# Two graph networks on one core: attention vectors centred in the setup, and three groups of instructions put elsewhere in their engines' order

### Which function is being tuned?

```python
# network 0, for each of 3 layers; adj gets the diagonal added
si, sj = x @ attn_w[l, :d], x @ attn_w[l, d:]
scores = si[:, :, None] + sj[:, None, :] + attn_b[l]
scores = jnp.where(scores >= 0, scores, 0.2 * scores)
attn = jax.nn.softmax(jnp.where(mask, scores, -jnp.inf), axis=-1)
agg = jnp.einsum('bij,bjd->bid', attn, x)
h = layernorm(x + agg, g1[l], beta1[l])
ff = jax.nn.gelu(h @ W1[l] + b1[l], approximate=False) @ W2[l] + b2[l]
x = layernorm(h + ff, g2[l], beta2[l])
# network 1
Wh = jnp.matmul(h, W)
e = jnp.where(adj > 0, _leaky((Wh @ a1)[:, :, None] + (Wh @ a2)[:, None, :]), -9e15)
h_prime = jnp.einsum('bij,bjf->bif', jax.nn.softmax(e, axis=1), Wh)
return _leaky(h_prime)
# around them
h = jnp.maximum(_layernorm(x), 0.0); x = x + network0(h, adj)
h = jnp.maximum(_layernorm(x), 0.0); x = x + network1(h, adj)
```

### What does the change do?

Four things change.

- In the setup each attention vector of layers 1 and 2 has its mean taken off, so that the dot products need no correction by the row's mean. `ff_norm` then only multiplies them by the deviation; the bias is added to `s_i` in `neighbour_max`, ahead of its wait for TensorE's row. The two scalings of `s_j` go from the head of `neighbour_max` to its end.
- In late slots all four final exps stand behind gelu 1 and around the two halves of `ff_apply`, and gelu 2 behind them (before, the first two exps stood at the end of the slot before, and gelu 2 ahead of the others). VectorE's two scalings stand behind the scores. TensorE does the products of chunks 0 and 1 and the scores' row ahead of `up` 4, and the products of chunks 2 and 3 behind it; GpSimd does the low part of gelu 2 behind the layer's input. `h_rest` stands inside the loop of `final_bounded`.
- Gelu 6 goes ahead of the input's normalisation and of the mask's copy; GpSimd's `residual_shift` goes behind the low parts 5 and 6.
- `final_mask` of slot 5 goes behind `neighbour_max`, and, where the scores' row does not come directly behind `up_first`, the first residual transposes stand ahead of `up` 2.

```diff
-                down(n, side, layer, 0, s.late[0] if s.late is not None else None, s.masks_in)
+                down(n, side, layer, 0, s.late[0] if s.late is not None else None, s.masks_in, (0,) if not soon else ())
                 down(n, side, layer, 1)
-                if s.attend and s.late is None and (s.layer_a > 0 or s.begins):
+                if s.late is not None:
+                    final_out(s.late[0], acc[s.other], (0, 1), n - 1)
+                if s.attend and (s.layer_a > 0 or s.begins):
                     scores_row(n + 1)
                 up(n, layer, 4)
...
                 if s.late is not None:
-                    final_out(s.late[0], free, (0, 1), n - 1)
-                if s.late is not None:
-                    scores_row(n + 1)
                     final_out(s.late[0], free, (2, 3))
...
                     gelu(n, layer, 1)
-                    gelu(n, layer, 2)
+                    if s.late is None:
+                        gelu(n, layer, 2)
+                    else:
+                        final_exps(s.late[0], (0, 1))
                     if not s.begins:
                         ff_apply(n - 1, other, 0)
                     if s.late is not None:
                         final_exps(s.late[0], (2, 3))
                     if not s.begins:
                         ff_apply(n - 1, other, 1)
+                    if s.late is not None:
+                        gelu(n, layer, 2)
...
                     gelu(n, layer, 5)
+                    gelu(n, layer, 6)
                     if s.prepare is not None:
                         input_apply(s.prepare, s.side)
                     if s.keep is not None:
                         keep_mask(*s.keep)
-                    gelu(n, layer, 6)
...
-                    if s.final is not None:
-                        final_exps(s.final[0], (0, 1))
...
-            def neighbour_max(n, side):
-
-                dve.tensor_scalar(s_j8[:, :], s_j, 1.0 - SLOPE, None, ALU.mult)
-                dve.tensor_scalar(s_j2[:, :], s_j, SLOPE, None, ALU.mult)
+            def neighbour_max(n, side, layer):
+
+                if layer > 0:
+                    dve.tensor_scalar(s_i, s_i, bias_col[:, 0, layer:layer + 1], None, ALU.add)
                 dve.wait_ge(sj_bc.sem, sj_bc.at(n))
...
+                dve.tensor_scalar(s_j8[:, :], s_j, 1.0 - SLOPE, None, ALU.mult)
+                dve.tensor_scalar(s_j2[:, :], s_j, SLOPE, None, ALU.mult).then_inc(sj_scaled.sem, 1)
...
-                    for t in (1, 0):
-                        last = dve.scalar_tensor_tensor(out=raw_dots[:, t, :], in0=mean[:, :],
-                                                        scalar=minus_sum[:, t, layer:layer + 1],
-                                                        in1=raw_dots[:, t, :], op0=ALU.mult, op1=ALU.add)
-                    last.then_inc(dots_ready.sem, 1)
-                    dve.wait_ge(dots_ready.sem, dots_ready.at(turn, 1))
-                    dve.tensor_tensor(raw_dots[:, :, :], raw_dots[:, :, :],
+                    dve.tensor_tensor(s_both[:, :, :], raw_dots[:, :, :],
                                       rstd[:, :].rearrange("p (o c) -> p o c", o=1).broadcast_to([P, 2, NC]),
-                                      ALU.mult).then_inc(dots_ready.sem, 1)
-                    dve.wait_ge(dots_ready.sem, dots_ready.at(turn, 2))
-                    dve.tensor_tensor(s_both[:, :, :], raw_dots[:, :, :],
-                                      bias_col[:, :, layer:layer + 1].broadcast_to([P, 2, NC]),
-                                      ALU.add).then_inc(s_ready.sem, 1)
+                                      ALU.mult).then_inc(s_ready.sem, 1)
...
+                if late is not None:
+                    final_scale(late, 0)
+                    final_scale(late, 1)
...
-                if step is not None:
-                    h_rest(*step)
+                    if step is not None and j == 1:
+                        h_rest(*step)
...
-                    if s.side == 1 and s.layer == LAST:
-                        final_mask(pair * 2 + 1, 1)
-                    neighbour_max(n + 1, other)
+                    neighbour_max(n + 1, other, s.layer_a)
...
                         if s.prepare is not None and s.side == 1:
+                            final_mask(pair * 2 + 1, 1)
                             prepare_masks(s.prepare, 1, (0,))
...
-                    gelu_rest(n, 2)
+                    if s.late is None:
+                        gelu_rest(n, 2)
...
+                    if s.late is not None:
+                        gelu_rest(n, 2)
...
+                    gelu_rest(n, 5)
+                    gelu_rest(n, 6)
                     if s.layer == LAST:
                         residual_shift(pair, s.side)
-                    gelu_rest(n, 5)
-                    gelu_rest(n, 6)
```

More of the change, by code:

```diff
@@ L108, in gnn_program @@
         per_layer = vec_all[:, VECS:VECS + 6 * LAYERS].rearrange("p (k l) -> p k l", l=LAYERS)
-        bias_col, minus_sum = per_layer[:, 0:2, :], per_layer[:, 2:4, :]
+        bias_col, minus_mean = per_layer[:, 0:2, :], per_layer[:, 2:4, :]
         both_col = per_layer[:, 4:6, :].rearrange("p k l -> p (k l)").rearrange("p (l k) -> p l k", l=LAYERS)
@@ L158, in gnn_program @@
         max_ready = sem("max_ready")
+        sj_scaled = sem("sj_scaled")
         row_chain = sem("row_chain", 3)
@@ L185, in gnn_program @@
         ln2_apply = sem("ln2_apply", 2)
-        dots_ready = sem("dots_ready", 2)
         dots_done = [sem(f"dots_done{b}") for b in range(2)]
@@ L228, in gnn_program @@
             weight_loads.append((W2[l].rearrange("(k p) f -> p k f", p=P), w2_hi[:, l], w2_lo[:, l], FC, D))
-        SETUP = 6 * (LAYERS - 1) + 2 * KC
+        SETUP = 8 * (LAYERS - 1) + 2 * KC
         SMALL = 9
@@ L471, in residual, with down @@
                               start=(c % 2 == 0 and k == 0), stop=False, is_transpose=True, skip_group_check=True)
-            def down(n, side, layer, f, rows_of=None, masks_of=None):
+            def down(n, side, layer, f, rows_of=None, masks_of=None, turned=()):
                 by, turn = lo_turn(f)
@@ L484, in down @@
                             pe.wait_ge(mask_ready.sem, mask_ready.at(masks_of, c + 2))
-                        residual(n, side, c)
+                        if c not in turned:
+                            residual(n, side, c)
                     cols = (c % 2) * D
@@ L547, in start_of @@
                 pe.wait_ge(h_act.sem, h_act.at(n))
-                if s.attend and s.layer_a == 0 and not s.begins:
+                soon = s.attend and s.layer_a == 0 and not s.begins
+                if soon:
                     scores_row(n + 1)
+                else:
+                    residual(n, side, 0)
                 up(n, layer, 2)
                 up(n, layer, 3)
-                down(n, side, layer, 0, s.late[0] if s.late is not None else None, s.masks_in)
+                down(n, side, layer, 0, s.late[0] if s.late is not None else None, s.masks_in, (0,) if not soon else ())
                 down(n, side, layer, 1)
-                if s.attend and s.late is None and (s.layer_a > 0 or s.begins):
+                if s.late is not None:
+                    final_out(s.late[0], acc[s.other], (0, 1), n - 1)
+                if s.attend and (s.layer_a > 0 or s.begins):
                     scores_row(n + 1)
@@ L893, in neighbour_max @@
                                          op0=ALU.mult, op1=ALU.subtract).then_inc(row_chain.sem, 1)
+                dve.tensor_scalar(s_j8[:, :], s_j, 1.0 - SLOPE, None, ALU.mult)
+                dve.tensor_scalar(s_j2[:, :], s_j, SLOPE, None, ALU.mult).then_inc(sj_scaled.sem, 1)
             def bounded_scores(n, side, graph_before=None):
+                dve.wait_ge(sj_scaled.sem, sj_scaled.at(n))
                 dve.wait_ge(low_ready.sem, low_ready.at(n))
@@ L974, in ff_norm @@
                     gelu_high(n + 1)
-                if late is not None:
-                    final_scale(late, 0)
                 def half(b):
@@ L998, in ff_norm @@
                 half(1)
-                if late is not None:
-                    final_scale(late, 1)
                 if follows and scores is None:
@@ L1003, in ff_norm @@
                 if scores is not None:
-                    step_next, layer, turn = scores
-                    for t in (1, 0):
-                        last = dve.scalar_tensor_tensor(out=raw_dots[:, t, :], in0=mean[:, :],
-                                                        scalar=minus_sum[:, t, layer:layer + 1],
-                                                        in1=raw_dots[:, t, :], op0=ALU.mult, op1=ALU.add)
-                    last.then_inc(dots_ready.sem, 1)
-                    dve.wait_ge(dots_ready.sem, dots_ready.at(turn, 1))
-                    dve.tensor_tensor(raw_dots[:, :, :], raw_dots[:, :, :],
-                                      rstd[:, :].rearrange("p (o c) -> p o c", o=1).broadcast_to([P, 2, NC]),
```

(24 more changed lines are left out.)

### What did one profiled run look like?

The page is one execution under the profiler, slowest core; times in us unless marked ns, Lnnn a source line. Parts: engine busy times, 40 slices in busy tenths (PEclk is TensorE's granted clock), DMA queues, the critical chain, the costliest instruction groups (busy, mean ns, idle before and its releaser), DMA issues.

```text
span 2124.5 us, 30899 instructions
## 1 busy us (share of the span) xinstructions
PE 1907.7 (90%) x11009; PEld 1618.6 (76%) x11009; DVE 1637.2 (77%) x4980; ACT 1254.6 (59%) x1948; POOL 880.9 (41%) x703
## 2 busy tenths in 40 slices
PE   3888899998998989999899998999899898999995
PEld 2777777787787877778778777777787787777874
DVE  6778887688777887878878688777886678876765
ACT  3555566566666565665665655656556666565662
POOL 2345453335433444333534344433443334533351
PEclk9999999999999999999999999999999999999998
DMA  4000100010000110001100001000100011000100
GB/s 159 21 30 21 60 11 21 1 40 31 11 21 1 40 41 1 21 1 41 40 1 21 11 35 35 1 21 21 50 11 15 7 39 32 11 11 1 31 1 20
DMA packets 40626, 52.34 MB, mean 25 GB/s; under 512 B 2926, under 2 KB 30872, under 8 KB 40472
## 3 DMA queue, kind: packets, MB, share of 16 engines
q1 hardware_dynamic: 40472, 50.37, 7.3%
HBM read 41.97 MB, written 8.39 MB: 24 GB/s over the span
## 4 chain that ended last, share of the span: by engine, by line
PE 42%; DVE 35%; POOL 9%; ACT 8%; issue 7%; DMA 0%; DVEq 0%; POOLq 0%; ACTq 0%
PE acc L423 11%; PE acc L489 9%; PE ps_u L462 7%; PE acc L526 5%; DVE probs L910 4%; POOL columns L1236 4%; PE acc L508 3%; PE ps_t L386 2%; POOL probs L1276 2%; DVE junk L983 2%; DVE probs L1049 2%; DVE columns L992 2%; DVE junk L881 2%; DVE probs L1053 2%; DVE stats L970 2%
## 5 line engine op out<-in xcount | busy, mean ns | idle before, releaser
L489 PE MATMUL acc<-w_hi,gelu_hi 128*128 128x256 f32 x1536 | 475.7, 310 | 0.0
L702 ACT ACTIVATE g_full<-ps_u,vec_all 128x512 f32<-128x512 f32 x384 | 259.1, 687 | 348.8 <-PE ps_u L462 186.6
L1270 POOL TENSOR_TENSOR gelu_lo<-g_full,gelu_hi 128x512 fp32r<-128x512 f32 x240 | 312.9, 1308 | 320.9 <-ACT gelu_hi L710 260.6
L489 PE MATMUL acc<-w_lo,gelu_hi 128*128 128x256 f32 x1536 | 437.7, 285 | 0.0
L489 PE MATMUL acc<-w_hi,gelu_lo 128*128 128x256 f32 x1536 | 437.5, 285 | 0.0
L423 PE MATMUL acc<-x_nat,probs 128*128 128x257 f32 x1536 | 374.8, 393 | 34.1 <-ACT probs L677 22.8
L423 PEld LDWEIGHTS acc<-x_nat,probs 128*128 128x128 f32 x1536 | 279.4, 191 | 127.2 <-ACT probs L677 42.9
L1236 POOL TENSOR_TENSOR columns<-columns 128x4 f32<-128x4 f32 x128 | 136.0, 1063 | 533.2 <-DVE columns L842 533.2
L489 PEld LDWEIGHTS acc<-w_hi,gelu_hi 128*128 128x128 f32 x1536 | 298.7, 194 | 4.9
L489 PEld LDWEIGHTS acc<-w_lo,gelu_hi 128*128 128x128 f32 x1536 | 298.5, 194 | 5.1
L489 PEld LDWEIGHTS acc<-w_hi,gelu_lo 128*128 128x128 f32 x1536 | 295.9, 193 | 0.0
(11 more groups left out here) (129 smaller groups left out, 3703.3 us busy)
## 6 DMA issues: line engine op xcount, KB each, us to landing
adj_in<-adj_dram SPq DMA_DIRECT2D x64, 256.0 KB, 2.7
x_nat<-x_dram SPq DMA_DIRECT2D x16, 512.0 KB, 5.2
x_res<-x_dram SPq DMA_DIRECT2D x16, 512.0 KB, 4.2
out_dram<-x_res SPq DMA_DIRECT2D x64, 128.0 KB, 1.7
x_res<-L_gnn_W_dram SPq DMA_DIRECT2D x5, 1024.0 KB, 5.6
mask_g<-L_gnn_W_dram SPq DMA_DIRECT2D x1, 1024.0 KB, 12.3
attn_row<-L_gnn_attn_w_dram SPq DMA_DIRECT2D x1, 512.0 KB
g_row<-L_gnn_g_dram SPq DMA_DIRECT2D x1, 384.0 KB
```

The costliest lines, as they stand in the source:

```text
L489: last = pe.matmul(acc[side][c // 2][:, cols:cols + D], h[:, r, tok], w[:, layer, f, :], start=False, stop=(f == FC - 1 and i == 2), skip_ ...
L702: full = act.activation(g_full[:, f % 2, :], ps_u[f % 2][:, :], ACT.Gelu, bias=b1_col[:, layer, f:f + 1])
L1270: pool.tensor_tensor(gelu_lo[:, f % RING, :], g_full[:, f % 2, :], gelu_hi[:, f % RING, :].bitcast(F32), ALU.subtract).then_inc(lo_done[0] ...
```

### How long did it take before?

| what | value |
|---|---|
| time, median of 3 | 2128.69 us (2128.28 to 2129.1) |
| the profiled execution, own time | 2126.3 us |
| its span in the trace | 2124.5 us |
| TensorE busy | 1907.7 us (90%), weight loads 1618.6 us |
| VectorE busy | 1637.2 us (77%) |
| ScalarE busy | 1254.6 us (59%) |
| GpSimd busy | 880.9 us (41%) |
| mean granted TensorE clock | 0.969 |
| chain that ended last | PE 42%, DVE 35%, POOL 9%, ACT 8%, issue 7% |

### Faster or slower?

The edit saved 1.1% of the run time.

The change makes the kernel faster by 1.2%: 2103.74 us (2101.96 to 2105.29) against 2128.49 us, a ratio of 0.9885, interval 0.9869 to 0.99. The profiled execution's span fell from 2124.5 to 2103.5 us.

A forecast was written before the change was run, and what follows sets the result against it. TensorE, busy for 90% of the span, was taken to lose time in waits on short VectorE chains: 32 + 16 + 10 - 5 = 53 us, less a fifth about 43 us, so 2086 us, range 2062 to 2112.

The forecast's parts named there:

- The scores' row: Slots 2 and 4, first pair's 1 and 3: of TensorE's 34.7 us wait for s_both, about 32 us off.
- Slot 5: TensorE's 21.5 us wait for neighbour_max's columns: mask and s_j scalings leave that chain, about 16 us off.
- The transposes: Normalised tokens' transposes wait 27.8 us; in slots 2, 4 and 5 gelu 6 comes earlier, about 10 us off.
- The late slots: 14 late slots: no gain, down 0 still waits for GpSimd's low part; products wait for scalings, about 5 us lost.
- its other side: Ahead of late products TensorE waits 4 us in 14 late slots; 56 us eat gain, near 2138 us; slower 0.06.
- a fifth of the sum: Gains that come back as waits of the next stage (exps, GpSimd's low parts): 53 us becomes about 43 us.

### Why was the prediction right, and where its sum was not?

The kernel became faster by 24.7 us, from 2128.49 to 2103.74. The main cause is the shorter score chain, VectorE's way from the features to the attention scores, in slots 2 and 4 of each pair (and 1 to 4 of the first): done alone, it takes the kernel to 2072.25 us, 55.3 us less than the kernel before measured beside it (2127.51). The regrouping of the late slots (1 and 3, which finish the last attention layer) gives 32.5 us of it back: with that part alone undone, the kernel takes 2071.24 us. The forecast was 2086 us in a range of 2062 to 2112, so direction and range held; that the total came out near is luck, since two large errors had opposite signs.

- The scores' row: forecast as 32 us, the length of TensorE's wait for the scores. The mechanism was right, the size too small: 55.3 us. Two things were left out. The chain lost more than the removed instructions' 1.8 us, because the multiplication that stays went from 1157 to 154 ns: it now falls between two GpSimd instructions, where before it began just after one and ended with it. And with the waits the falls of TensorE's clock became fewer (mean granted clock 0.969 before, 0.988 with the score chain alone): all matmuls together took 32.2 us less in the profile, and TensorE's idle time fell by 24.0 us. The falls became fewer behind waits that did not change, too: in the late slots six of fourteen waits of 1.3 us had one before, and none with the score chain alone; why is not shown. A fall of the clock is worth 1.3 us in slot 4 and at most 0.4 us in slot 2, where a later wait hides it; there that later wait became shorter too.
- Slot 5: forecast as 16 us off, since the mask and two scalings leave the chain that TensorE waits for. The wait did go, from 21.5 to 3.4 us, but the slot became longer, from 39.3 to 40.6 us (40.0 us where the clock did not fall). VectorE has no slack there: the mask, moved behind the maximum, ran beside GpSimd's additions (mean of its group 453 ns against 340) and still stood ahead of the scores. TensorE's waits changed place: with the mask put back it waits 22.7 us for the columns again, but 13.8 us in place of 25.2 for VectorE to read the attention's sums, and no longer 7.6 us for a low part that VectorE works out, and the kernel is 5.6 us faster. The scalings gave nothing by themselves: with the score chain alone, where they have left this chain too, the wait is still 21.3 us. This step of the prediction failed: it took a wait's length for the gain without asking what VectorE would do next.
- The transposes: forecast as 10 us. Their wait fell by 14.3 us and slot 4 by 2.4 us beyond what the score chain alone gave; but the moves other than the score chain and the late regrouping (gelu 6, the mask, h_rest, the first transposes) leave 1.0 us together, so nothing of that stays in the time: slots 1, 3 and 5 are longer by as much.
- The late slots: forecast as 5 us lost, measured as 32.5 us. Right was that TensorE, though sooner there, still waits ahead of down 0 for GpSimd's first low part. That wait of 2.1 us stands in place of two of 1.3 and 0.3 us, and behind eleven of the fourteen the granted clock fell; but this cost nothing, since late slots took 47.0 us with the fall and without it. What cost time was the wait for the scalings, taken for small. Standing behind the scores, they run beside GpSimd's work on the layer's input and take 1128 ns in place of 351. With the same scalings in VectorE's accumulating form, at 477 ns, the kernel takes 2083.57 us, 20.2 us less. Keeping TensorE busy in the wait ahead of down 0 on top of that brought the clock back to 1.00 but no time (2083.88 us): the products then wait for the scalings. The danger that the prediction named as its other side, a wait ahead of the late products, was the real one; it priced it at 4 us a slot and took it for unlikely. Measured, the late slots became 2.8 to 3.1 us longer.
- That a fifth of the sum would come back as new waits was a guess, not a reading, but waits did come back: with the score chain alone 34.7 us of waits were gone and TensorE's idle time fell by 24.0 us. The wait of the attention's products for VectorE to read their sums, for one, rose from 11.2 to 18.6 us.

What stays open: the 12.3 us between the kernel with accumulating scalings and the one with the late part put back. By slots, slot 3 makes 8.4 us of it (45.3 against 44.1 us) and slot 5 makes 3.9 us (40.6 against 40.0 us, with a fall of the clock in three of six against none). TensorE's wait of 1.1 us for the scalings points to their place behind the scores, but the accumulating form also brought a multiplication that took 1.05 us beside GpSimd in a late slot of the fourth pair, so part may be the price of that form. A kernel with the new grouping and the scalings ahead of GpSimd's work was not tried.

### What carries over to other kernels?

Before a VectorE instruction is moved, look at what GpSimd runs at its new time: the same scaling took 351 ns in one place and 1128 ns in another, and a small multiplication that falls between two GpSimd instructions took 154 ns, and 1157 ns where it began just after one. A wait that TensorE loses is not the gain: it was more where falls of the clock and a later wait went with it (55 us from 35), and less than nothing where the engine waited for has no slack (the last slot of a pair, where the kernel is 5.6 us faster with the wait put back). A fall of the clock costs time where the matmuls set the pace (1.1 to 1.3 us a slot) and none where a later wait hides it (47.0 us with and without). Put a change of several moves on the chip in parts: here one of the parts alone was 31 us faster than all together.

### What did the runs show of the hardware?

VectorE's small instructions stretch beside GpSimd: a scaling of 128x4 elements took 162 ns on the mean with the score chain alone and 319 ns in the kernel after, where in one slot of each of seven pairs it ran beside a GpSimd instruction and took about 1.2 us. A multiplication of 128x8 took 154 ns on the mean in the kernel after and 1157 ns in the kernel before.

TensorE's granted clock fell behind waits of 1.3 to 2.1 us, but not behind all waits of one length: in the kernel before behind eight of the eighteen waits of 1.6 to 2.0 us for the scores, and in six of the fourteen late slots, behind waits of 1.3 us (in none of them with the score chain alone, where these waits are as long); in the kernel after behind eleven of the fourteen waits of 2.1 us. In single stretches of 5 to 6 us behind such a wait the mean was 0.73 and 0.67. Where a late slot of the kernel before had a fall it took 44.8 us, and 43.8 us without.
